# Zero-tile products in three waits of TensorE, between a block's output and its experts' products

## The chip, the cores and the metric

The kernel runs on one Trainium2 chip, on all 8 of its cores: two dies of four cores each (cores 0 to 3 and 4 to 7). Each core has TensorE (matrix products), VectorE, ScalarE and GpSimd, and SyncE, which here only starts DMAs. Each core computes 128 of the 1024 rows of the output; the cores exchange nothing. The metric is the device time of one execution in microseconds, set by the slowest core. Less is better.

## The reference

A gated cross-attention block with a parallel feed-forward part, and behind it a mixture of 8 experts, both added to `x` through a tanh gate:

```python
x = x + tanh(g_xattn[0]) * xattn(_layernorm(x), ctx_1024, ...)
x = x + tanh(g_ffn[0]) * ffn(_layernorm(x), ...)

# xattn: 16 heads of 64, one k and v for all heads, context of 512 rows
q = (layer_norm(x) @ Wq); k, v = split(layer_norm(context) @ Wkv)
out = softmax(q @ k.T * scale) @ v -> @ Wo
out = out + silu(gate) * h @ Wff2

# ffn: 8 experts of width 64 in 4 groups, the best 2 groups, then the best 4 experts
scores = sigmoid(x @ gate_w.T)
y = silu(x @ Wg) * (x @ Wu) @ Wd          # all experts
out = sum over experts(y * cw) + mlp(x, Wg_s, Wu_s, Wd_s)
```

`x` is (4, 256, 128) and `ctx_1024` (4, 512, 128), in fp32.

## The kernel before

Each core holds 128 rows of `x` and the 512 context rows of its batch entry. The 16 heads are worked through in 8 units of two heads. For each unit TensorE makes scores in two chunks of 256 context rows, ScalarE their exponentials, and TensorE the products with the values. All eight banks of PSUM are laid out by hand, and so is the order of each engine: the program of an engine is the order of the code in its block, and semaphores (`wait_ge`) hold an instruction until another engine has done its part. TensorE's whole order is in the block that is printed below.

This is the stretch that matters here, the tail. After the last unit, `block_output` (line 391) adds the products of the transposed outputs `oT` with `wof2` into bank 3 (lines 445 to 448). VectorE makes from it `x1` (line 719), the centred `xc` (line 721), the variance `var2` (lines 723 to 725), and, once GpSimd has raised that to the power -0.5 (`rstd2`, line 243), the normalised `z` (line 727). TensorE meanwhile does this, in its order:

- 4 end fillers (`WARMUPS_END`, line 449): fp16 products of `warm`, a 128x16 tile of zeros, with one column of it broadcast to 512 columns. They write 16 rows of bank 7 (`bX`), and nobody reads them. 14 of the same products (`WARMUPS`, line 257) stand at the start of the program.
- It waits for `xc` and transposes it (line 454). ScalarE copies the result to `xcT` (line 570).
- It waits for `xcT` and multiplies it with the router's 8 columns of `wgus` (line 457). ScalarE makes the scores `sc` (line 573), on which VectorE ranks groups and experts up to `sel` (line 746).
- It waits for `z` and transposes it (line 459). ScalarE copies the result to `zT` (line 575), and then loads its table for Silu (line 577).
- It waits for `zT`, and makes the 9 expert products of 128x128 in fp32 (lines 468 to 472). Each is two instructions on TensorE, so there are 18. They fill banks 0 to 3 and 5: `b_g` (banks 0 and 2), `b_u` (banks 1 and 3), and `b_sh`.

Behind them ScalarE makes `sg`, `us` and `ss` (lines 581 to 588), VectorE and GpSimd the gated `au` (lines 753 and 248), VectorE `hsT` (line 750) and `h` (line 762), TensorE the products with `wd` (line 481), and VectorE `outt` (line 773), which SyncE stores.

All matrix products go through the helper `mm` at line 253, so in the rows they all have its line, and are told apart by their tiles. All of PSUM is called `ps`.

Of the kernel before, what the change touches and what calls it, by code (L numbers as in the profile page):

```python
# [5 lines left out]
P = 128  # L6
# [11 lines left out]
def flamingo_gated_moe(nc, x, ctx_in, par, wq_d, wf1_d, wof2_d, wgus_d, wd_d, wds_d, out, dims):  # L18
# [30 lines left out]
    WARMUPS, WARMUPS_END, WARM_ROWS = 14, 4, 16  # L49

    with ExitStack() as stack:
        def sb(name, shape, dt=F32):
            return stack.enter_context(nc.sbuf_tensor(name, shape, dt))
# [10 lines left out]
        bC, bX = bank[6], bank[7]  # L64
# [6 lines left out]
        b_g, b_u = [bank[0], bank[2]], [bank[1], bank[3]]  # L71
# [14 lines left out]
        warm = sb("warm", [P, WARM_ROWS], F16)  # L86
# [164 lines left out]
        def _(pe):  # L251
            def mm(o, l, r, start=True, stop=True):
                return nc.tensor.matmul(o, l, r, start=start, stop=stop)  # L253
# [137 lines left out]
            def block_output(units):  # L391

                for u in units:
                    pe.wait_ge(oT_ready, u + 1)
                    last = mm(b_w[:, 0:DIM], oT[:, u, :], wof2[:, u, :], start=False, stop=(u == UNITS - 1))
                return last
# [49 lines left out]
            transpose_output(u)  # L446
            block_output(range(u - 2, u))
            block_output([u]).then_inc(w_done, 1)
            for _ in range(WARMUPS_END):
                mm(bX[0:WARM_ROWS, :], warm[:, :], warm[:, 0:1].broadcast_to([P, 512]))  # L450


            pe.wait_ge(xc_ready, 1)
            nc.tensor.transpose(b_xc[:, 0:P], xc[:, :], ident[:, :]).then_inc(xcT_done, 1)
            pe.wait_ge(ld_g, 16)
            pe.wait_ge(xcT_ready, 1)
            mm(b_r[:, 0:E], xcT[:, :], wgus[:, C_ROUTER:C_ROUTER + E]).then_inc(r_done, 1)
            pe.wait_ge(z_ready, 1)
            nc.tensor.transpose(b_z[:, 0:P], z[:, :], ident[:, :]).then_inc(zT_done, 1)
            pe.wait_ge(zT_ready, 1)  # L460

            def expert_products(banks, base, half):
# [371 lines left out]
```

## Time and profile before

| | before |
|---|---|
| time, median of 3 runs | 53.41 us (the three: 53.49, 53.41, 50.29) |
| time of the profiled execution | 50.09 us |
| its span, slowest core (core 3) | 48.0 us (48.04) |
| spans of the 8 cores | 46.8, 46.9, 46.6, 48.0, 47.0, 46.9, 46.4, 47.1 us (core 7's: 47.08) |
| core 3: busy TensorE, VectorE, ScalarE, GpSimd | 42.6, 29.9, 33.4, 19.5 us |

The span runs from the first to the last instruction of a core; the time of the execution is longer by what lies around it. PE is TensorE's products, PEld its loading of weights, DVE is VectorE, ACT ScalarE, POOL GpSimd. Times in rows are microseconds from the start of the core's span, unless ns is said. The granted clock is a share of TensorE's full clock: 1.00 is 2.4 GHz and 0.50 is 1.2 GHz. The trace of an instruction on TensorE shows its latency, so instructions that follow each other overlap in the rows: the step from one start to the next says how fast they run. A few records of products can be missing.

### The profile page before, as it was taken

What the parts mean: (1) busy time and instruction counts of PE and PEld (TensorE: products, weight loads), DVE (VectorE), ACT (ScalarE), POOL (GpSimd) and SP (SyncE); (2) the same over time, 40 slices, a digit from 0 to 9 for tenths busy, and PEclk for the clock granted to TensorE, in tenths of its full rate; (3) what the DMA queues carried; (4) which work ended last, traced back from release to release, by engine and by line L of the source; (5) the groups of instructions that cost most, each with busy time, mean ns of one, the idle gap of its engine ahead of it and who ended that gap; (6) DMA issues with size and microseconds to landing.
All of it is one profiled execution on the core that took longest, in us unless ns stands there. A gap on an engine that the chain in (4) does not pass through costs nothing.

```text
span 48.0 us, 1154 instructions; the slowest of 8 cores (46.4 to 48.0 us)
## 1 busy us (share of the span) xinstructions
PE 42.6 (89%) x416; PEld 31.5 (66%) x416; DVE 29.9 (62%) x85; ACT 33.4 (70%) x79; POOL 19.5 (41%) x32
## 2 busy tenths in 40 slices
PE   2999997989998999989999999999999757999900
PEld 0333236969495777768786879999996137994700
DVE  2107874199999999996777668283022758527820
ACT  0662377799999999999999999995952229930000
POOL 4710000130002689699999998909000130050000
PEclk9999999999999999999999999999999999555998
DMA  0198820670033089987100000000000000000001
GB/s 0 51 176 219 259 92 3 153 263 17 0 79 82 3 133 312 274 346 291 53 0 0 20 0 0 7 0 14 0 0 0 0 0 0 0 0 0 0 0 55
DMA packets 1685, 3.49 MB, mean 73 GB/s; under 512 B 208, under 2 KB 1040, under 8 KB 1680
## 3 DMA queue, kind: packets, MB, share of 16 engines
q1 hardware_dynamic: 1392, 3.25, 24.3%
q10 hardware_dynamic: 288, 0.17, 1.1%
q8 instruction: 3, 0.05, 0.5%
q14 instruction: 2, 0.02, 0.1%
HBM read 3.16 MB, written 0.07 MB: 67 GB/s over the span
## 4 chain that ended last, share of the span: by engine, by line
PE 66%; ACT 14%; DVE 11%; issue 3%; POOL 1%; DVEq 0%; ACTq 0%; POOLq 0%
PE ps L253 39%; PE ps L318 7%; PE ps L307 5%; PE ps L355 3%; PE ps L357 3%; PE ps L353 3%; ACT L547 3%; DVE mx L669 3%; DVE qa L663 2%; ACT ph L513 2%; ACT p L511 2%; PE ps L369 2%; ACT qa L494 2%; PE ps L350 2%; ACT qb L499 1%
## 5 line engine op out<-in xcount | busy, mean ns | idle before, releaser
L239 POOL TENSOR_TENSOR pl<-p,ph 128x512 f16<-128x512 f32 x14 | 16.0, 1159 | 7.6 <-ACT ph L513 7.4
L669 DVE TENSOR_REDUCE mx<-ps 128x2 f16<-128x1024 f32 x8 | 9.8, 1224 | 1.6 <-PE ps L253 1.4
L511 ACT ACTIVATE p<-ps 128x512 f32<-128x512 f32 x16 | 9.7, 606 | 0.0
L513 ACT ACTIVATE ph<-ps 128x512 f16<-128x512 f32 x15 | 9.2, 613 | 0.0
L253 PE MATMUL ps<-warm 128*16 128x512 f16 x18 | 7.1, 568 | 0.9 <-POOL warm L211 0.9
L355 PE MATMUL ps<-vm,ph 128*128 128x64 f16 x60 | 6.4, 196 | 0.0
L353 PE MATMUL ps<-vm,ph 128*128 128x65 f16 x60 | 6.3, 193 | 0.0
L357 PE MATMUL ps<-vm,pl 128*128 128x65 f16 x60 | 6.3, 192 | 0.0
L318 PE MATMUL ps<-qb,kb 128*128 128x256 f16 x32 | 6.1, 271 | 0.2 <-ACT qb L499 0.2
L307 PE MATMUL ps<-qa,ka 128*128 128x256 f16 x32 | 6.1, 272 | 0.0
L353 PEld LDWEIGHTS ps<-vm,ph 128*128 128x128 f16 x60 | 5.7, 97 | 0.0
L355 PEld LDWEIGHTS ps<-vm,ph 128*128 128x128 f16 x60 | 5.6, 97 | 0.1
L357 PEld LDWEIGHTS ps<-vm,pl 128*128 128x128 f16 x60 | 5.6, 100 | 0.0
L253 PEld LDWEIGHTS ps<-warm 128*16 128x16 f16 x18 | 2.0, 121 | 4.8 <-issue 3.5
L253 PE MATMUL ps<-ka,qa 128*128 128x512 f16 x16 | 4.8, 379 | 0.1
L663 DVE TENSOR_TENSOR qa<-ps,qa 64x384 f16<-64x384 f32 (+1 forms) x6 | 3.1, 512 | 1.2 <-ACT qa L494 1.1
L307 PEld LDWEIGHTS ps<-qa,ka 128*128 128x128 f16 x32 | 2.7, 98 | 1.7
L318 PEld LDWEIGHTS ps<-qb,kb 128*128 128x128 f16 x32 | 2.7, 97 | 1.7 <-issue 1.5
L253 PE MATMUL ps<-zT,wgus 128*128 128x128 f32 x18 | 3.4, 373 | 0.4 <-ACT zT L575 0.4
L253 PEld LDWEIGHTS ps<-zT,wgus 128*128 128x128 f32 x18 | 3.2, 273 | 0.6 <-ACT zT L575 0.6
L231 POOL COPY qb<-qa 64x512 f16<-64x512 f16 x1 | 0.6, 604 | 6.8 <-ACT qa L494 6.8
L499 ACT ACTIVATE qb<-ps 64x256 f16<-64x256 f32 x8 | 3.1, 391 | 0.2
(119 smaller groups left out, 75.7 us busy)
## 6 DMA issues: line engine op xcount, KB each, us to landing
wof<-in_wof SPq DMA_DIRECT2D x1, 768.0 KB, 7.1
wgus<-in_wgus SPq DMA_DIRECT2D x1, 580.0 KB, 8.0
wq<-in_wq SPq DMA_DIRECT2D x1, 512.0 KB, 5.8
wf<-in_wf SPq DMA_DIRECT2D x1, 512.0 KB, 4.1
cs<-in_ctx SPq DMA_DIRECT2D x2, 128.0 KB, 3.3
wd<-in_wd SPq DMA_DIRECT2D x1, 256.0 KB, 7.3
qb<-qa SPq DMA_DIRECT2D x2, 96.0 KB, 2.1
pars<-in_par ACTq DMA_DIRECT2D x1, 103.0 KB, 4.0
```

Source lines behind the costliest of these rows:

```text
L239: nc.gpsimd.tensor_tensor(pl[:, n % PSLOTS, :], p32[:, n % PSLOTS, :], ph[:, n % PSLOTS, :], ALU.subtract).then_inc(pl_ready, 1)
L253: return nc.tensor.matmul(o, l, r, start=start, stop=stop)
L307: nc.tensor.matmul(o[:, i * 2 * P:(i + 1) * 2 * P], ka[:, k0:k0 + P], qa[:, hs, :], start=(i == 0), stop=False, skip_group_check=True)
L318: last = nc.tensor.matmul(o[:, i * 2 * P:(i + 1) * 2 * P], kb[:, k0:k0 + P], qb[:, hs, :], start=False, stop=True, skip_group_check=True)
L353: nc.tensor.matmul(o[:, ones], ph[:, n % PSLOTS, c0:c0 + P], vm[:, t, 0:OW], start=first, stop=False, skip_group_check=True)
L355: nc.tensor.matmul(o[:, h * OW:h * OW + DH], ph[:, n % PSLOTS, c0:c0 + P], vm[:, t, OW:VW], start=False, stop=False, skip_group_check=True)
L357: last = nc.tensor.matmul(o[:, ones], pl[:, n % PSLOTS, c0:c0 + P], vm[:, t, 0:OW], start=False, stop=end, skip_group_check=True)
L499: nc.scalar.activation(qb[0:DH, 2 * u:2 * u + 2, :], bC[0:DH, 0:2 * P].rearrange("p (h q) -> p h q", h=2), ACT.Copy).then_inc(crow_ready, 1)
L511: last = nc.scalar.activation(p32[:, n % PSLOTS, :], bank_of(n), ACT.Exp, scale=SM_SCALE)
L513: last = nc.scalar.activation(ph[:, n % PSLOTS, :], bank_of(n), ACT.Exp, scale=SM_SCALE)
L663: last = nc.vector.tensor_tensor(qa[DH:P, hs, :], o[h * DH:(h + 1) * DH, :, :], qa[0:DH, hs, :], ALU.subtract)
L669: nc.vector.tensor_reduce(mx[:, hs], bM, AX_X, ALU.max).then_inc(mx_ready, 1)
```

## The change

Two filler products are added in each of the three waits of the tail: after the transpose of `xc`, after the router's product, and after the transpose of `z`. They are the same product as the end fillers. The end fillers, still 4, are now written through the same helper, and all of them write bank 0 (`b_g[0]`), where they wrote bank 7 before.

```diff
             block_output([u]).then_inc(w_done, 1)
-            for _ in range(WARMUPS_END):
-                mm(bX[0:WARM_ROWS, :], warm[:, :], warm[:, 0:1].broadcast_to([P, 512]))
-
+
+            def keep_warm(count):
+                for _ in range(count):
+                    mm(b_g[0][0:WARM_ROWS, :], warm[:, :], warm[:, 0:1].broadcast_to([P, 512]))
+
+            keep_warm(WARMUPS_END)
 
             pe.wait_ge(xc_ready, 1)
             nc.tensor.transpose(b_xc[:, 0:P], xc[:, :], ident[:, :]).then_inc(xcT_done, 1)
+            keep_warm(2)
             pe.wait_ge(ld_g, 16)
             pe.wait_ge(xcT_ready, 1)
             mm(b_r[:, 0:E], xcT[:, :], wgus[:, C_ROUTER:C_ROUTER + E]).then_inc(r_done, 1)
+            keep_warm(2)
             pe.wait_ge(z_ready, 1)
             nc.tensor.transpose(b_z[:, 0:P], z[:, :], ident[:, :]).then_inc(zT_done, 1)
+            keep_warm(2)
             pe.wait_ge(zT_ready, 1)
```

TensorE's order in the tail, with the semaphores that a row waits for; - is before, + after, and `ps<-warm` is a filler:

```order
 L253 MATMUL ps<-warm 16x512 x4
-L454 MATMUL ps<-ident,xc 128x128 [waits xc_ready]
+L457 MATMUL ps<-ident,xc 128x128 [waits xc_ready]
+L253 MATMUL ps<-warm 16x512 x2
 L253 MATMUL ps<-wgus,xcT 128x8 [waits xcT_ready,ld_g]
-L459 MATMUL ps<-ident,z 128x128 [waits z_ready]
+L253 MATMUL ps<-warm 16x512 x2
+L464 MATMUL ps<-ident,z 128x128 [waits z_ready]
+L253 MATMUL ps<-warm 16x512 x2
 L253 MATMUL ps<-zT,wgus 128x128 [waits zT_ready]
```

The fillers wait for nothing and nobody waits for them. No instruction changed its place against another, and the other engines' orders are as they were, apart from line numbers.

## Rows read from the trace of the kernel before

**Rows 1.** Cores: span, mean granted clock of TensorE.

```profile
core 3: 48.0 us, clock 0.960
...
core 7: 47.1 us, clock 0.992
```

**Rows 2.** The page's slices, granted clock in tenths: core 3, then core 7.

```profile
PEclk9999999999999999999999999999999999555998
...
PEclk9999999999999999999999999999999999999996
```

**Rows 3.** Windows of core 3: length, busy PE, PEld, DVE, ACT, POOL, clock, DMA.

```profile
40.00:41.00 1.00, 1.00 (x8) 1.00 (x9) 0.84 (x5) 1.00 (x1) 0.00 (x0) 0.90 0.00 0
...
44.00:45.00 1.00, 0.89 (x7) 0.59 (x7) 0.94 (x4) 0.00 (x0) 0.00 (x0) 0.90 0.00 0
```

**Rows 4.** Timeline of core 3, TensorE: start, us, engine, line, operation, tiles, idle.

```profile
36.82 1.04 PE L253 MATMUL ps<-warm 128*16 128x512 f16 x4
...
39.93 3.45 PE L253 MATMUL ps<-zT,wgus 128*128 128x128 f32 x18 [0.37 <-ACT zT L575]
```

**Rows 5.** Timeline of core 7, TensorE, the same stretch.

```profile
36.84 1.04 PE L253 MATMUL ps<-warm 128*16 128x512 f16 x4
37.80 0.33 PE L454 MATMUL ps<-ident,xc 128*128 128x128 f32 x1
38.59 0.36 PE L253 MATMUL ps<-wgus,xcT 128*128 128x8 f32 x2 [0.46 <-ACT xcT L570]
39.24 0.33 PE L459 MATMUL ps<-ident,z 128*128 128x128 f32 x1 [0.30 <-DVE z L727]
39.94 2.27 PE L253 MATMUL ps<-zT,wgus 128*128 128x128 f32 x18 [0.37 <-ACT zT L575]
```

**Rows 6.** The chain that ended last, core 3: start, us, what.

```profile
39.93 3.46 PE ps L253 x18
...
43.41 0.44 DVE au L753
```

**Rows 7.** The chain that ended last, core 7.

```profile
39.91 1.28 ACT L577
...
42.13 0.29 DVE hsT L750
...
42.47 0.44 DVE au L753
```

**Rows 8.** Waits of TensorE, core 7, 36 to 46: us, times, longest.

```profile
PE ps L253 <- ACT xcT L570: 0.5, 1, 0.5
...
PE ps L253 <- ACT zT L575: 0.4, 1, 0.4
PE ps L459 <- DVE z L727: 0.3, 1, 0.3
```

**Rows 9.** Window of core 7, columns as in rows 3.

```profile
38.00:40.00 2.00, 0.88 (x5) 0.50 (x4) 1.10 (x7) 0.92 (x4) 0.55 (x1) 1.00 0.00 0
```

**Rows 10.** Timelines of TensorE in short windows, which show single instructions, core 3.

```profile
36.62 0.28 PE L253 MATMUL ps<-wof,oT 128*128 128x128 f32 x1
36.82 0.38 PE L253 MATMUL ps<-warm 128*16 128x512 f16 x1
...
37.26 0.60 PE L253 MATMUL ps<-warm 128*16 128x512 f16 x2
...
38.57 0.25 PE L253 MATMUL ps<-wgus,xcT 128*128 128x8 f32 x1 [0.46 <-ACT xcT L570]
```

**Rows 11.** Timeline of core 3, VectorE's `xc` and the weights of its transpose.

```profile
37.32 0.29 DVE L721 SCALAR_TENSOR_TENSOR xc<-x_sum,x 128x128 f32<-128x128 f32 x1
...
37.78 0.14 PEld L454 LDWEIGHTS ps<-ident,xc 128*128 128x128 f32 x1 [0.43 <-DVE xc L721]
```

**Rows 12.** Timeline of core 7, weights of the router's product.

```profile
38.56 0.30 PEld L253 LDWEIGHTS ps<-wgus,xcT 128*128 128x128 f32 x2 [0.62 <-issue]
```

**Rows 13.** Instructions of line 253 in the first 8 us, core 3.

```profile
L253 PE MATMUL ps<-warm x14: 511/634/634, 0.9 to 6.4; 128*16 128x512 f16 x14
```

## Prediction

> **What bounds the kernel now.** I read the spans of the cores first [rows 1]. The time is that of the slowest core, and core 3 stands alone: 48.0 us at a mean granted clock of 0.960, where the other seven need at most 47.1 us, core 7 as the slowest of them at 0.992. So the first question is what core 3 does that core 7, the next slowest, does not. The slices of the page [rows 2] show the place: TensorE's clock is at full until slice 34, then three slices read 5 (the level of 1.2 GHz, where full is 2.4), then full again; on core 7 no such dip stands within the work. Stretches of 1 us [rows 3] narrow it: the clock reads 0.90 in 40 to 41 and 0.90 in 44 to 45, with the slices of 5 between. So the clock fell at about 40.8 us and rose at about 44.2 us.
>
> Next I laid the timelines of TensorE in the tail side by side [rows 4, 5]. Up to the experts' products the two cores are within 0.02 us of one another: the 4 end fillers (products with the zero tile `warm`) start at 36.82 and 36.84, the first expert product at 39.93 and 39.94. Then the 18 product instructions take 3.45 us on core 3 and 2.27 us on core 7: 1.18 us more. The chain that ended last says how much of it arrives. On core 3 it runs through these products into `au`, which starts at 43.41 [rows 6]. On core 7 [rows 7] the products are not on it: it runs over ScalarE's table load (1.28 us) and what stands behind it there to `hsT`, and `au` starts at 42.47. Hence 43.41 - 42.47 = 0.94 us arrive of the 1.18, and that is the 48.0 - 47.1 of the spans.
>
> In front of the products lie three waits of TensorE [rows 8]: 0.46 us for `xcT`, 0.30 us for `z`, 0.37 us for `zT`. From 38 to 40 us TensorE is busy for 0.88 of 2 us [rows 9], the emptiest stretch between the block's output and the products.
>
> **The change part by part.** It adds 6 filler products, two in each of these waits, and lets the end fillers write bank 0 instead of bank 7. It removes nothing, and no other engine gets an instruction.
>
> Bank: TensorE alone writes bank 0 there, in its own order, and the first expert products write it later from fresh. The next reader (`sg`) waits for those. Its last reader before is the exponential of chunk 14, for which unit 7's outputs have waited long ahead of the fillers. So the new bank costs nothing.
>
> Price of a filler at full clock: the 4 end fillers take 1.04 us in all and 0.38 us singly, so they start (1.04 - 0.38) / 3 = 0.22 us apart [rows 5, 10]. Price of an entry: the last pass before them starts at 36.62 and the first filler at 36.82, so 0.20 us [rows 10]; between the fp32 passes themselves it is (2.27 - 0.28) / 17 = 0.12 us [rows 5], the lower bound. Price of the exit: fillers start at 36.82, 37.04, 37.26 and 37.48 on core 3, `xc` is written at 37.32 + 0.29 = 37.61, and the transpose that wants it loads its weights only at 37.78 [rows 4, 11]. So an instruction that is already released starts 0.30 us after the start of the last filler; the lower bound is 0.22, the filler's own step. A group of two thus holds TensorE for 0.20 + 0.22 + 0.30 = 0.72 us after the start of the instruction ahead of it (bounds from below 0.12 + 0.22 + 0.22 = 0.56). Now the three waits, in core 7's times:
>
> First group: the transpose starts at 37.80, so TensorE is free at 38.52; the router's weights load at 38.56 today [rows 12]. Hidden, with 0.04 to spare.
>
> Second group: the router product is two instructions over 0.36 us, each 0.25 long [rows 5, 10], so the second starts at 38.59 + 0.11 = 38.70. Free at 38.70 + 0.72 = 39.42, where `z` is wanted at 39.24 [rows 5]. Exposed: 0.18 us (by the lower bound 39.26, so 0.02). What queues behind is the transpose of `z`, and behind that `zT`, the table load and the experts, so all of it arrives at the end.
>
> Third group: from the transpose of `z` to the first product it is 39.94 - 39.24 = 0.70 us today; the group holds TensorE for 0.72. Exposed 0.02 us for the products, and covered there, since core 7's chain waits for ScalarE's table load and not for products. ScalarE takes `zT` from the transpose, which stands ahead of the fillers. I take the upper figures (they are those of the same kind of filler in the same tail): +0.18 us.
>
> The Trainium skill, in "TensorE: Matmul & The Clock Gate", on the array's architecture and its queue depths, says that TensorE pulls a weight load ahead of products in flight. By that the weights of `z` would be loaded while the last filler runs, and the second group would cost 0.02 us instead of 0.18; the row of the exit (the load at 37.78, its data ready at 37.61) doesn't show it, and I stay with the row.
>
> What it gives: if the clock of such a core stays at full, it comes in like core 7. The profiled execution took 50.09 us with a span of 48.04, so 2.05 us lie around the span. The sum: 47.08 (core 7) + 0.18 + 2.05 = 49.31 us, against 50.09: -1.6%. Of the three timings shown, 50.29 is of the same kind; the other two, 53.41 and 53.49, have no counterpart in any row, and the median of 53.41 is one of them. My sum says nothing of those 3.2 us, and I neither add nor remove them.
>
> **The rivals.**
> A, the forecast: the fillers keep the clock, at 0.18 us. For it: core 3 alone fell, and just after the emptiest stretch; the end fillers are of the same kind, and the clock stands at full through them. **49.3 us.** Chance 0.58.
>
> B, the fall stays. For it: when core 3's clock fell, products had been running for 0.87 us already (39.93 to 40.8), and seven cores with the same waits did not fall, so these waits alone don't decide. Then 48.04 + 0.2 + 2.05 = **50.3 us**, 0.4% slower, nothing that can be told from no change. Chance 0.18. The Trainium skill bears on this: the page "TensorE: Matmul & The Clock Gate", in its section "Why this matters for your kernels", warns of idle gaps between bursts that are far longer than this tail's 0.46 us. By it these waits wouldn't cost the clock and the fillers would only cost their 0.18 us; core 3's fall in the trace speaks against it.
>
> C, no core falls in the runs that are compared. One core of eight fell in the one execution I can see. If none falls, before stands at 47.08 + 2.05 = 49.13 and the change at **49.3 us**, +0.4%. Chance 0.11.
>
> D, the other side: the clock falls ahead of the fillers. At the low clock the 14 start-up fillers start (6.4 - 0.9) / 13 = 0.42 us apart [rows 13]. A group then holds TensorE for 0.20 + 0.42 + 0.50 = 1.12 us. First group: free at 38.92 instead of 38.56, the router 0.36 late, its second instruction at 39.06; second group: free at 40.18 where `z` is wanted at 39.24, +0.94; third: 1.12 against 0.70, +0.42. At the low clock products are on the chain, so 1.36 us arrive on top of core 3's 48.04: 49.4 + 2.05 = **51.45 us**, +2.7%. It decides from about 1.0 us of exposed fillers on (2% of 50.09), so only if the fall comes before the second group, near 38.9 instead of 40.8; none of the eight cores shows that. At full clock even all six fillers exposed, 6 x 0.22 = 1.3 us, don't reach that side, since the fall's 0.94 us would be saved as well: 47.08 + 1.3 + 2.05 = 50.4, no change. Chance 0.07.
>
> E, more than the sum: runs of before lose more than the profiled one did (two cores, or a longer low stretch), while the change stands at 49.2. Chance 0.06, faster by over 2%.
>
> **How the numbers follow.** The likeliest is A, 49.3 us. About 2% is what a measurement of this kernel can tell from no change, and 2% under 50.09 is 49.09. A is at -1.6%, and against the timing of 50.29 at -1.9%; with the second group at its lower bound it is 49.15, or -2.3% against 50.29. So I give a quarter of A to faster: 0.15, and with E 0.21. D and the far ends of B give slower 0.09. The rest, 0.70, is within 2%. A's own range: from 49.0 (second group at 0.02, and 0.15 us of scatter) to 49.8 (each of the three groups exposed by 0.2 us). B and the fully exposed fillers reach 50.4. Beyond that stands what the three timings show and no row explains: two of three at 53.4. The changed kernel has the same body, so its median may be one of those, which I hold for one in three; less than that can't be left out, so the range goes from 48.9 to 53.5.
>
> **What would show each step.** In the profile of the changed kernel: no slice of any core below full clock between 36 us and the last product, and the cores' spans within 0.8 us of each other; two fillers each after the transpose of `xc`, after the router product and after the transpose of `z`; the idle time of TensorE before the first two products gone or under 0.1 us; the router's weights loading where they did; the transpose of `z` starting about 0.2 us later after `z` is written (0.04 today); the table load on ScalarE still on the chain, with `au` 0.18 us later than core 7's, counted from the end fillers. The forecast is wrong if a core still reads 0.5 among the products (B), if fillers start 0.42 us apart (D), or if the first or third group holds up what follows by more than 0.1 us.

## The result, and the profile after

| | before | after |
|---|---|---|
| time, median | 51.85 us (4 runs, 50.12 to 53.49) | 49.45 us (4 runs, 49.39 to 53.07) |
| profiled execution, its slowest core's span | 50.09, 48.0 us | 49.44, 47.4 us |
| lowest mean clock of a core in it | 0.960 | 0.982 |
| ratio after to before | | 0.9844, 95% interval 0.9802 to 0.9887 |

The change makes the kernel 1.6% faster, and the interval holds no 1. Executions in which two cores of one die stood at a mean clock of 0.82 to 0.87, as in the 53.07 us of after (0.86, spans of 50.5 and 51.0 us), are in no ratio, count or median further down, and the ratios also leave out those over 1.5% above the fastest of their kernel or with one die over 1% longer than the other, among them 13 of the 17 of the kernel before beside the changed kernel's second run.

Three of the changed kernel's cores, span and mean granted clock, to be read against [rows 1]; they are the lowest clock and the two ends of the spans:

```profile
core 2: 47.1 us, clock 0.982
...
core 5: 46.9 us, clock 1.000
...
core 7: 47.4 us, clock 1.000
```

And the slices of its slowest core, core 7, against [rows 2]:

```profile
PE   2999997989998999989999999999999999995800
...
PEclk9999999999999999999999999999999999999999
```

No core stands out any more: all eight lie within 46.9 and 47.4 us, and the digits 5 within the work are gone. (Clocks of 0.98 come from the time behind the last product.) What the fillers cost is in the timeline of core 7 (start, us, engine, line, operation), against [rows 5, 12]:

```profile
36.88 1.04 PE L253 MATMUL ps<-warm 128*16 128x512 f16 x4
...
37.84 0.33 PE L457 MATMUL ps<-ident,xc 128*128 128x128 f32 x1
...
38.10 0.60 PE L253 MATMUL ps<-warm 128*16 128x512 f16 x2
...
38.63 0.39 PE L253 MATMUL ps<-wgus,xcT 128*128 128x8 f32 x2
38.95 0.28 DVE L733 TENSOR_SCALAR z<-xc,rstd 128x128 f32<-128x128 f32 x1 [0.67 <-POOL rstd L243]
...
38.95 0.60 PE L253 MATMUL ps<-warm 128*16 128x512 f16 x2
...
39.48 0.14 PEld L464 LDWEIGHTS ps<-ident,z 128*128 128x128 f32 x1 [0.43 <-DVE z L733]
...
39.74 0.60 PE L253 MATMUL ps<-warm 128*16 128x512 f16 x2
...
40.27 2.27 PE L253 MATMUL ps<-zT,wgus 128*128 128x128 f32 x18
...
44.98 0.35 DVE L779 SCALAR_TENSOR_TENSOR outt<-ps,routed_scale,base 128x128 f32<-128x128 f32 x1 [0.21 <-PE ps L253]
```

"0.60 x2" with 0.38 for one is again a step of 0.22 us. `z` is written at 38.95 + 0.28 = 39.23, and its transpose starts at 39.48: 0.25 us after it, where it was 0.04 before. The experts' products take 2.27 us. From the start of the end fillers to the start of `outt` it is 44.98 - 36.88 = 8.10 us, against 44.74 - 36.84 = 7.90 us on core 7 of before, so the price of all six fillers is 0.20 us. The `outt` of before, on core 7 and then on its fallen core 3:

```profile
44.74 0.35 DVE L773 SCALAR_TENSOR_TENSOR outt<-ps,routed_scale,base 128x128 f32<-128x128 f32 x1 [0.21 <-PE ps L253]
...
45.68 0.35 DVE L773 SCALAR_TENSOR_TENSOR outt<-ps,routed_scale,base 128x128 f32<-128x128 f32 x1 [0.20 <-PE ps L253]
```

The chain that ended last in the changed kernel passes through six instructions of line 253 (the first group's fillers, the router's product, the second group's fillers), the transpose of `z`, and then, as on core 7 before [rows 7], over ScalarE's table load:

```profile
38.17 1.38 PE ps L253 x6
39.55 0.27 PE ps L464
39.82 0.02 issue
39.84 0.28 ACT zT L581
40.12 0.02 issue
40.14 1.28 ACT L583
```

### The profile page after: what moved, and what is told of

It is laid out like the page before. It is cut to its first block, busy times and chain, and to the rows that moved or that the text cites. A ratio compares the mean times of both kernels' runs of the same rounds, so it can differ in the third digit from the quotient of the medians.

```text
span 47.4 us, 1166 instructions; the slowest of 8 cores (46.9 to 47.4 us)
## 1 busy us (share of the span) xinstructions
PE 42.6 (90%) x422; PEld 30.5 (64%) x422; DVE 29.8 (63%) x85; ACT 33.3 (70%) x79; POOL 19.5 (41%) x32
## 4 chain that ended last, share of the span: by engine, by line
PE 65%; ACT 19%; DVE 8%; issue 2%; POOL 0%; DVEq 0%; ACTq 0%; POOLq 0%
PE ps L253 37%; PE ps L318 7%; PE ps L307 5%; PE ps L355 4%; PE ps L357 3%; PE ps L353 3%; ACT L583 3%; ACT L553 3%; DVE mx L675 3%; DVE qa L669 2%; ACT ph L519 2%; ACT p L517 2%; PE ps L369 2%; ACT qa L500 2%; PE ps L350 2%
## 5 line engine op out<-in xcount | busy, mean ns | idle before, releaser
L253 PE MATMUL ps<-warm 128*16 128x512 f16 x24 | 8.9, 525 | 0.9 <-POOL warm L211 0.9
L510 ACT ACTIVATE oT<-ps 128x128 f32<-128x128 f32 x8 | 2.3, 284 | 1.2 <-PE ps L369 1.2
L500 ACT ACTIVATE qa<-ps 64x384 f16<-64x384 f32 (+1 forms) x6 | 2.7, 446 | 0.4 <-PE ps L253 0.4
```

The source lines that it names most:

```text
L500: last = nc.scalar.activation(qa[0:DH, 2 * a + h:2 * b:2, :], o[h * DH:(h + 1) * DH, :, :], ACT.Copy)
```

## The experiments

Three explanations stood against each other. One: the fillers keep up the clock of cores that would fall. Two: whether a core falls is chance, and the profiled execution of before happened to catch it. Three: the end fillers' other bank does it. Every run lists span and mean clock of each core, so falls can be counted. The mean clocks part by themselves: they are either 0.981 or more, or 0.965 or less. The second sort is counted as fallen; in every profile taken, the cores of the first sort read below full only at the end, behind the work, and each of the second sort has a low stretch among the products. Names such as 2, 1, 2 are the numbers of fillers in the three waits. The twelve kernels ran on three chips, four on each, each time beside the kernel before:

```
fillers (end; waits)       executions  fallen cores   median us   before there
0; 0,0,0                        6      30 of 48         51.33       50.76
4; 0,0,0 (before)              38     107 of 304        50.47
4; 0,0,0, bank 0                6      18 of 48         50.50       50.15
4; 1,0,0                        6       0 of 48         49.26       50.31
6; 0,0,0                        6       0 of 48         49.26       50.31
4; 2,0,0                        4       0 of 32         49.22       50.15
4; 0,2,0                        6       0 of 48         49.48       50.15
4; 0,0,2                        6       0 of 48         49.28       50.15
4; 2,0,2                        6       0 of 48         49.67       50.76
4; 2,1,2                        4       0 of 32         49.66       50.76
4; 2,2,2 (the change)          11       0 of 88         49.81       50.76
4; 2,0,0, real data             6       0 of 48         49.23       50.31
4; 2,0,0, zT on VectorE         6       0 of 48         49.28       50.31
```

The last column is the median of the kernel before beside it, on the same chip; times of different chips are not to be compared closely.

**The change once more.** Edit: none, the changed kernel itself.

> The changed kernel itself, again, beside the kernel before. Theory 1 (the fillers keep the clock of a core that would fall): every execution of it has all cores above a mean clock of 0.975 and takes 49.3 to 49.5 us, and the kernel before takes 50.1 to 50.3 with at least one core at a mean clock near 0.96. Ratio 0.984. Theory 2 (the fall is a matter of chance and the first comparison caught it only in the kernel before): the kernel before has executions at 49.1 us with no core fallen, the changed kernel has some at 50.3, and the ratio is near 1.00. Theory 3 (the other bank of the end fillers does it): same times as theory 1 here; a kernel with the bank alone tells it apart.

Measured: 49.81 us against 50.76, ratio by the comparison 0.9912 (0.9858 to 0.9966). Not one of 88 core-executions fell, where in the kernel before each of its 17 executions there had between one and five fallen cores (38 of 38 in all three sets). Theory 2 is out: it had the kernel before at 49.1 us in some executions, and the fastest of the 38 took 49.95. The fall is an ordinary part of every execution of the kernel before, only on varying cores. The times lie 0.3 to 0.5 us above what I expected, on both kernels. I put that down to the chip, which isn't shown; it arises ahead of the tail, since on core 4, the slowest, the end fillers start at 37.34, where it was 36.88 on core 7 of the first profile, and from there to `outt` it is 8.10 us again:

```profile
37.34 1.04 PE L253 MATMUL ps<-warm 128*16 128x512 f16 x4
...
45.44 0.35 DVE L779 SCALAR_TENSOR_TENSOR outt<-ps,routed_scale,base 128x128 f32<-128x128 f32 x1 [0.21 <-PE ps L253]
```

The gain in medians is 0.95 us, 1.9%.

**One filler in the middle, and none.**

```diff
-            keep_warm(2)      # between the router's product and z
+            keep_warm(1)
```

> Two, one and two fillers: the second group, between the router's product and the transpose of z, has one. By the price in the profile of the changed kernel (entry 0.18, exit 0.31 us) TensorE is free 0.49 us after the second router instruction, at about the time z is there. Theory 1: the clock still holds, the transpose of z starts within 0.05 us of z being written, and the time is 0.2 us under the changed kernel, 49.25 us, ratio 0.980. If the cost of the second group is not the fillers' but something else, 49.45 us stays.

> No filler between the router's product and z. Theory 1, if the two other groups are enough: 49.25 us as with one filler there. If the stretch becomes too empty without the middle group, a core shows a mean clock of 0.96 and the time goes to 50.1 us. Theory 2: no difference between all of these, 49.1 to 50.1 by chance.

The first measured 49.66 us, ratio 0.9899 (0.9826 to 0.9973), the second 49.67 us, 0.9899 (0.9828 to 0.9970). No core fell in either. The timeline of 2, 1, 2 (core 1, its slowest) around the middle group:

```profile
39.11 0.39 PE L253 MATMUL ps<-wgus,xcT 128*128 128x8 f32 x2
39.42 0.28 DVE L733 TENSOR_SCALAR z<-xc,rstd 128x128 f32<-128x128 f32 x1 [0.67 <-POOL rstd L243]
...
39.43 0.38 PE L253 MATMUL ps<-warm 128*16 128x512 f16 x1
...
39.76 0.14 PEld L464 LDWEIGHTS ps<-ident,z 128*128 128x128 f32 x1 [0.25 <-DVE z L733]
...
45.26 0.35 DVE L779 SCALAR_TENSOR_TENSOR outt<-ps,routed_scale,base 128x128 f32<-128x128 f32 x1 [0.21 <-PE ps L253]
```

`z` is there at 39.70 and its transpose starts at 39.76, 0.06 us after it, about as expected. From the end fillers at 37.36 to `outt` at 45.26 it is 7.90 us, the figure of before. So the second filler of the middle group is the whole price of the change, 0.20 us, and the first costs nothing. In the medians 0.15 us of it shows. The expected 49.25 us was low by the same 0.4 us as above.

**No end fillers.**

```diff
-    WARMUPS, WARMUPS_END, WARM_ROWS = 14, 4, 16
+    WARMUPS, WARMUPS_END, WARM_ROWS = 14, 0, 16
```

> The kernel before with its 4 end fillers left out, so the tail is emptier than before. Theory 1: the clock falls in more cores than the one of the kernel before, 3 or more of 8 with a mean clock under 0.97, and the time is 50.1 to 50.6 us, no less than the kernel before. Theory 2 (fillers don't matter for it): as many falls as the kernel before, and the same time within 0.3%.

Measured: 51.33 us, ratio 1.013 (0.994 to 1.032, so by the ratio alone slower is not shown), with 30 of 48 cores fallen against 45 of 136 before. Theory 1 expected just this, and its times were too low: four cores are at 0.89, lower than any counted of the kernel before, where 0.92 is the lowest. In the profiled execution six of the eight cores fell:

```profile
core 0: 48.5 us, clock 0.965
...
core 3: 49.7 us, clock 0.891
core 4: 47.5 us, clock 1.000
```

Core 3's windows (columns as in [rows 3]) and, below them, the page's slices of the clock show that it fell earlier than in the kernel before, ahead of the products (which start at 39.94 and take 4.21 us), and stayed low to the end:

```profile
38.00:39.00 1.00, 0.36 (x2) 0.30 (x2) 0.33 (x2) 0.36 (x2) 0.55 (x1) 0.94 0.00 0
39.00:40.00 1.00, 0.54 (x2) 0.24 (x2) 0.79 (x6) 0.46 (x3) 0.00 (x0) 0.50 0.00 0
```

```profile
PEclk9999999999999999999999999999999655555555
```

```profile
39.94 4.21 PE L253 MATMUL ps<-zT,wgus 128*128 128x128 f32 x18 [0.37 <-ACT zT L575]
```

**The bank alone.** All three `keep_warm(2)` are left out of the changed kernel.

> The changed kernel with none of the six fillers: what is left of the change is the bank that the 4 end fillers write, 0 in place of 7. Theory 3 (the bank does it): no core under a mean clock of 0.975, 49.6 us. Theory 1: as the kernel before, 1 to 5 of 8 cores under 0.975 in each execution, 50.4 to 51.0 us, ratio 1.00 within 0.3%.

Measured: 50.50 us beside 50.15 of the kernel before, 0.7% above it where I expected 0.3% at most, with 18 of 48 cores fallen beside 29 of 80. Theory 3 is out. Its profiled execution gives a second picture of a fall, on core 2:

```profile
39.00:40.00 1.00, 0.58 (x3) 0.39 (x4) 0.77 (x5) 0.62 (x3) 0.00 (x0) 0.97 0.00 0
40.00:41.00 1.00, 1.00 (x6) 1.00 (x6) 0.86 (x5) 1.00 (x1) 0.00 (x0) 0.50 0.00 0
43.00:44.00 1.00, 1.00 (x7) 0.82 (x6) 0.31 (x1) 0.38 (x1) 0.00 (x0) 0.82 0.00 0
```

and from its timeline:

```profile
39.05 0.33 PE L462 MATMUL ps<-ident,z 128*128 128x128 f32 x1 [0.30 <-DVE z L730]
...
39.75 3.90 PE L253 MATMUL ps<-zT,wgus 128*128 128x128 f32 x18 [0.37 <-ACT zT L578]
...
45.96 0.35 DVE L776 SCALAR_TENSOR_TENSOR outt<-ps,routed_scale,base 128x128 f32<-128x128 f32 x1 [0.21 <-PE ps L253]
```

Here the clock fell at about 39.95, just as the products began, and they take 3.90 us in place of 2.27. From the transpose of `z` to `outt` it is 6.91 us, where core 7 of before needs 44.74 - 39.24 = 5.50 [rows 5]: the fall costs 1.41 us here, against 0.94 in the execution that I had read. In these two it cost the more, the more of the products it caught.

**One group alone.** Two fillers in one wait each, the other groups left out.

> Only the first group, two fillers between the transpose of xc and the router's product. If any two fillers in the stretch from 38 to 40 us are enough, no core falls and the time is 49.65 us, as with 2, 0, 2. If the number counts, falls get fewer than the kernel before's (45 in 136 core-executions) but don't end: one core in most executions, 49.9 to 50.4 us. If the place counts, this group and the third differ.

> Only the second group, two fillers between the router's product and the transpose of z. They cost 0.2 us on the path (as 2, 2, 2 against 2, 1, 2 showed). If two are enough: 49.85 us. If they aren't: 50.1 to 50.8 us, with one core or more under 0.975.

> Only the third group, two fillers between the transpose of z and the experts' products. Cost on the path at full clock 0.00 us. If two are enough: 49.65 us with no core under 0.975. If the number counts: as with the first group alone, 49.9 to 50.4 us. If the place counts: another time than with the first group alone, by 0.3 us or more.

Measured: 49.22 us, ratio 0.9801 (0.9732 to 0.9871); 49.48 us, 0.9852 (0.9797 to 0.9906); 49.28 us, 0.9813 (0.9758 to 0.9868). None fell, in any place. The times expected for that, 49.65 and 49.85, were worked out from the first set and are 0.4 us too high here. The middle group is again the dear one, by 0.2 us. The case that fewer fillers would leave some falls didn't come; the place is indifferent, apart from its price.

**One filler, and the two ahead of the waits.**

```diff
+            keep_warm(1)      # between the transpose of xc and the router's product; no others
```

> One filler alone, between the transpose of xc and the router's product. If the number of fillers decides, one is near the edge: falls in some executions (one core under 0.975 in 3 of 8 cores or fewer), 49.3 to 50.1 us. If one is enough, 49.3 us and no fall, and the other five fillers of the change buy nothing.

and in the kernel before, with nothing in the waits:

```diff
-    WARMUPS, WARMUPS_END, WARM_ROWS = 14, 4, 16
+    WARMUPS, WARMUPS_END, WARM_ROWS = 14, 6, 16
```

> The kernel before with 6 end fillers in place of 4, so the two more stand ahead of the transpose of xc, which then starts 0.44 us later; z is on the path and isn't held up by it (the router's product ends about when z is there). If only the number of products in the tail counts: no fall, 49.3 us, like two in a wait. If they must stand later, within 38 to 40 us: as the kernel before, 1 to 5 cores under 0.975 and 50.1 to 50.8 us.

Measured: 49.26 us, ratio 0.9811 (0.9773 to 0.9850), and 49.26 us, 0.9801 (0.9756 to 0.9846). Neither had a fallen core in 48. So one filler does what six do, and it needn't stand in a wait. The second kernel's fillers write bank 7, as those of before, which once more rules out the bank. Its waits for `xcT` and `zT` are as long as before (its timeline, core 4), but the wait for `z`, 0.30 us before [rows 8], is gone: the two fillers push the transpose of `xc` and the router's product back by 0.44 us, and the transpose of `z` starts as soon as TensorE is free:

```profile
36.98 1.47 PE L253 MATMUL ps<-warm 128*16 128x512 f16 x6
38.38 0.33 PE L454 MATMUL ps<-ident,xc 128*128 128x128 f32 x1
39.17 0.36 PE L253 MATMUL ps<-wgus,xcT 128*128 128x8 f32 x2 [0.46 <-ACT xcT L570]
39.39 0.33 PE L459 MATMUL ps<-ident,z 128*128 128x128 f32 x1
40.08 1.16 PE L253 MATMUL ps<-zT,wgus 128*128 128x128 f32 x8 [0.37 <-ACT zT L575]
```

(The last line is cut at 41 us.) So every kernel without falls has one of the three waits shorter or gone. Whether a filler that shortens none of them would do is not tested.

**Real data in the fillers.**

```diff
-                mm(b_g[0][0:WARM_ROWS, :], warm[:, :], warm[:, 0:1].broadcast_to([P, 512]))
+                mm(b_g[0][0:WARM_ROWS, :], ka[:, 0:WARM_ROWS], ka[:, :])
```

> The first group alone, but its two products read real data (16 columns of the keys, times all 512 of them) in place of the zero tile. If the clock goes by whether products run, and not by what they multiply, no difference from the zero tile: 49.3 us, no core under 0.975.

Measured: 49.23 us, ratio 0.9804 (0.9765 to 0.9843), no core fallen. Zeros (49.22 us with two, on another chip; 49.26 with one, on this) or keys make no difference here.

**What is next on the path.**

```diff
-            act.wait_ge(zT_done, 1)
-            nc.scalar.activation(zT[:, :], b_z[:, 0:P], ACT.Copy).then_inc(zT_ready, 1)
...
+            dve.wait_ge(zT_done, 1)
+            nc.vector.tensor_copy(zT[:, :], b_z[:, 0:P]).then_inc(zT_ready, 1)
             ranks(grank[:, :], grp[:, :], diff_g[:, :, :], NG)
```

> The first group alone, and the copy of zT moved from ScalarE to VectorE, behind its second step on the router's scores. ScalarE's table load for Silu, 1.28 us on the path at full clock, then starts after sc, at about 39.3 in place of 39.9, and ends by 40.6, before the first expert products are there. The path then goes over the products: au starts about when they end, 42.25 in place of 42.47. Time 0.2 us under the first group alone, 49.1 us. If VectorE's copy comes late behind its ranking, the products start later by as much and the time is 49.3 or more.

Measured: 49.28 us, ratio 0.9817 (0.9771 to 0.9863): nothing against one filler or two without it. The chain shows where the table load's time went (core 0):

```profile
39.62 0.17 DVE grp L742
39.79 0.02 issue
39.81 0.30 DVE zT L744
40.11 0.04 issue
40.16 1.84 PE ps L253 x14
42.00 0.02 issue
42.02 0.39 ACT sg L583
```

The table load has left the path, as meant. In its place stand VectorE's copy, which waits for two ranking steps, the products, and the second `sg` behind them. The transpose of `z` starts at 39.34 and the products at 40.16, 0.82 us later where it was 0.70; `au` starts at 42.51, so 3.17 us after the transpose, against 42.47 - 39.24 = 3.23 before. The second expectation, a late copy, is the one that held.

The kernels with one group, or one filler, outside the middle wait, and the one with 6 end fillers, all stand at 49.22 to 49.28 us. From the end fillers to `outt` it is 7.91 us with one filler and 7.90 with two more end fillers: 0.20 us less on the path than the change.

## Why the prediction was right or wrong

**The time.** 49.3 us was predicted by the sum for forecast A, and 49.45 us measured, 49.44 in the profiled execution. Of the missing 0.14 us 0.02 are the price and the rest the base: the sum took 47.08 + 0.18 = 47.26 us for the slowest span and it was 47.4, as the slowest unfallen core varies by some 0.3 us from run to run; around the span lay 2.0 us, as taken.

**What was wrong is the forecast of no change.** I gave it 0.70, and the step that failed is "About 2% is what a measurement of this kernel can tell from no change". The measured interval is 0.43% to each side. The gain of A, 1.6% by my own sum, is nearly four times that; the chance of 0.58 that I gave A belonged to faster. The 2% stands in the prediction without any working; no row bore it out.

**The fall.** That core 3's clock is what sets the time, and that the fillers keep it, held: 0 of 88 against 107 of 304. The chances of the rivals rested on one execution. C (no core falls in the runs of before) occurred in none of 38; B (the fall stays) in none of the 14 executions of the changed kernel that are counted (11 here and 3 with the result); D (a fall ahead of the fillers) in none either. E, the case that before loses more than its profile shows, got 0.06. Its condition is the usual one on the chip of the first set: two fallen cores or more in 13 of 17 executions, five cores at 0.92; and a fall cost 1.41 us in the profile of the bank's kernel. Its result, faster by over 2%, did not come there: 1.9% in medians. The term "0.94 us arrive of the 1.18" is right for core 3 (45.68 - 44.74 = 0.94 at `outt` too), but it is the price of one mild fall at 40.8, not of the worst of eight cores in every execution.

**The prices.** Group by group on core 7 of the changed kernel: the first holds TensorE from 37.84 to 38.63, 0.79 us where I had 0.72, since the entry behind a transpose is 0.26 us and not 0.20; the router's weights load 0.03 us later than before, counted from the transpose. The middle one, after the change: the router's second instruction starts at 38.63 + 0.39 - 0.25 = 38.77, so entry 38.95 - 38.77 = 0.18, step 0.22, exit 0.31, exposed 0.21 for 0.18. The third delays the products by 0.09 us and is covered by the table load, as said. The sum, 0.18 predicted and 0.20 measured, is right, and so is the place where it arises.

**The exit.** Of the two prices that stood against each other the row's held. The Trainium skill, in "TensorE: Matmul & The Clock Gate", on the array's architecture, has TensorE pull weight loads ahead of products in flight; here, in the profile after, the weights of `z` load 0.25 us after `z` is written and only 0.31 us after the start of the second filler. So the trace doesn't agree for this load, which itself waits for a semaphore; why it isn't pulled ahead is not shown.

**Emptiness.** I had tied the fall to the stretch from 38 to 40 us and to its waits. The tie to one place is too narrow: each of the three waits serves, and so do two fillers ahead of them, which leave the waits for `xcT` and `zT` as they were and take away the one for `z`. The same page of the Trainium skill, in "Why this matters for your kernels", warns of idle gaps between bursts far longer than these. The traces agree in so far as no single gap decides: the longest, 0.46 us for `xcT`, is still there in the kernels with the second or the third group alone, and none of their 96 cores fell. But they show the clock falling all the same, in 107 of 304, in a tail of the kernel before whose gaps are all short.

## What to carry to other kernels

A core whose mean granted clock is a few per cent lower than its neighbours' is worth a look at its slices: a short low stretch that met the products cost 0.94 us on one core here and 1.41 us on another, and each of 38 executions had it on one core of eight at least. Add the fewest filler products that stop it, where TensorE waits anyway, and work out entry, step and exit against the wait: here 0.18, 0.22 and 0.31 us, so the middle wait hid one filler and not two. Judge what a comparison can resolve by its interval, not by a figure put down beforehand.

## What the runs showed of the hardware

- How sharply the falls end: with 4 end fillers a third of all cores fell, with a fifth filler, in the wait for `xcT`, none of 48, and with no end fillers 30 of 48, some of them at a mean clock of 0.89.
- What the filler products multiply didn't matter: two products of the zero tile gave 49.22 us and two of the keys 49.23 (on another chip), and no fall.
- A clock that fell ahead of the products stayed at 0.50 through them to the end of the work on one core (core 3 without end fillers); in the two other falls shown above it came back at about 44.2 us (core 3 of before) and within 43 to 44 us (core 2 with the bank alone, 0.82 in that stretch).
- Stepping between kinds of product costs TensorE time: 0.26 us from an fp32 transpose to the first fp16 filler, 0.31 us from the last filler's start to an fp32 load that was already released, where fillers among themselves take 0.22.
